# Graph attention layer: the first two tiles of the table stage go part by part of W, and loads and casts are reordered

### What does this kernel compute?

```python
h_all = jnp.einsum('nf,rof->rno', x, W).reshape(R, N, H, D)   # N=3125, F=256, R=8, H=8, D=32
h_src = h_all[edge_type, src]                                  # E=50000 edges, sorted by dst
h_dst = h_all[edge_type, dst]
s = (h_src * attn_src).sum(-1) + (h_dst * attn_dst).sum(-1)    # (E, H)
s = where(s > 0, s, 0.2 * s)
amax = maximum(segment_max(s, dst), 0)
w = exp(s - amax[dst]);  w = w / (segment_sum(w, dst) + 1e-12)[dst]
y = segment_sum(h_src * w[..., None], dst).reshape(N, H * D)
out = layernorm(x + y)
```

### What was edited?

Tiles 0 and 1 are computed chunk by chunk: chunk 0 of both, then chunk 1 of both, and so on, in eight PSUM banks (tile 0 in psH, tile 1 in psX and psE). The first part of W goes first on ScalarE's queue and the second on SyncE's; x of two tiles comes in the first load; the attention vectors, the edges and the later loads of x and W wait for the fourth part of W. Thirteen matmuls on ones precede the work instead of nine. ScalarE casts x of tile n+2 after the first chunk of tile n instead of after the fourth, and the last part of W after chunk 2 of tile 1. VectorE's order check moves behind the second pair of products, and the low part of the score weights ahead of its final reduction. TensorE computes the 256 head columns of the tails of tiles 0 and 1 ahead of its wait for the score weights, and the 128 score columns after it. The edge index is turned at tiles 10 and 11 instead of 9 and 10.

```diff
+FIRST = 2
-WARM = 9
+WARM = 13
...
-        INDEX_AT, TURN_AT, ENDS_AT = (9, 10), 13, 14
+        INDEX_AT, TURN_AT, ENDS_AT = (10, 11), 13, 14
...
+        def kept(n, c):
+            return FIRST * c + n + 1 if n < FIRST else 4 * n + c + 1
+        def bank_of(n, c):
+            return (psX + psE)[c] if n == 1 else psH[c]
...
-            sp.dma_start(xf[:, 0, 0, :, :]..., xT[0, :, 0, :, :]...).then_inc(xt_in[0], 16)
-            sp.dma_start(Wf[:, 0:HCOLS], WT[:, 0:HCOLS]).then_inc(w_in[0], 16)
-            load_W(1)
-            load_W(3)
+            sp.dma_start(xf[:, 0, 0:FIRST, :, :]..., xT[0, :, 0:FIRST, :, :]...).then_inc(xt_in[0], 16)
+            sp.dma_start(Wf[:, HCOLS:2 * HCOLS], WT[:, HCOLS:2 * HCOLS]).then_inc(w_in[1], 16)
+            load_W(2)
+            sp.dma_start(xf[:, 0, FIRST:XG, :, :]..., xT[0, :, FIRST:XG, :, :]...).then_inc(xt_in[1], 16)
+            sp.wait_ge(w_in[4], 16)
+            for a, v in enumerate((attn_src, attn_dst)):
+                sp.dma_start(attn_b[:, a, :], v...to_broadcast([P, F])).then_inc(attn_in, 16)
             sp.wait_ge(pads, 2)
             load_edges(dstE, dst, dst_in)
...
-            sp.dma_start(xf[:, 0, 1:XG, :, :]..., xT[0, :, 1:XG, :, :]...).then_inc(xt_in[1], 16)
             load_W(4)
             load_xT(1)
...
# tensor
-                if n >= 1:
-                    pe.wait_ge(h_out, (n - 1) * 4 + c + 1)
-                terms(psH[c][:, 0:HCOLS], n, cols_of(c)).then_inc(h_mm, 1)
+                if n >= FIRST:
+                    pe.wait_ge(h_out, kept(0 if n == FIRST else n - 1, c))
+                terms(bank_of(n, c)[:, 0:HCOLS], n, cols_of(c)).then_inc(h_mm, 1)
...
-            for n in range(EARLY):
+            for c in range(4):
+                for n in range(FIRST):
+                    chunk(n, c)
+            for n in range(FIRST, EARLY):
                 for c in range(4):
                     chunk(n, c)
-                if n == 2:
-                    test_order()
+            pe.wait_ge(wt_lo, 10)
+            pe.wait_ge(h_out, 4 * FIRST)
+            for n in range(2):
+                terms(psE[n][:, 0:SCOL - ACOL], n, slice(ACOL, SCOL))
+            test_order()
             pe.wait_ge(ws_lo, 1)
-            pe.wait_ge(wt_lo, 10)
-            for n in range(EARLY):
+            for n in range(2):
+                terms(psE[n][:, SCOL - ACOL:WCOLS - ACOL], n, slice(SCOL, WCOLS)).then_inc(sc_mm, 1)
+            for n in range(2, EARLY):
                 chunk_tail(n)
...
# scalar
-            act.dma_start(Wf[:, HCOLS:2 * HCOLS], WT[:, HCOLS:2 * HCOLS]).then_inc(w_in[1], 16)
-            act.dma_start(Wf[:, raw_of(2)], WT[:, raw_of(2)]).then_inc(w_in[3], 16)
-            for a, v in enumerate((attn_src, attn_dst)):
-                act.dma_start(attn_b[:, a, :], v...to_broadcast([P, F])).then_inc(attn_in, 16)
+            act.dma_start(Wf[:, 0:HCOLS], WT[:, 0:HCOLS]).then_inc(w_in[0], 16)
+            for c in (1, 3):
+                act.dma_start(Wf[:, raw_of(c)], WT[:, raw_of(c)]).then_inc(w_in[c + 1], 16)
...
             keep_x(0)
             keep_W(0)
+            keep_x(1)
             keep_W(1)
-            for n in range(EARLY):
+            keep_W(2)
+            keep_chunk(0, 0)
+            keep_W(3)
+            keep_chunk(1, 0)
+            keep_x(2)
+            keep_chunk(0, 1)
+            keep_chunk(1, 1)
+            keep_x(3)
+            keep_chunk(0, 2)
+            keep_chunk(1, 2)
+            keep_W(4)
+            keep_chunk(0, 3)
+            keep_chunk(1, 3)
+            for n in range(FIRST, EARLY):
                 keep_chunk(n, 0)
-                if n == 0:
-                    keep_W(2)
+                keep_x(n + 2)
                 keep_chunk(n, 1)
-                if n == 0:
-                    keep_W(3)
+                keep_chunk(n, 2)
                 if n == EARLY - 1:
                     act.wait_ge(wsc_made, 18)
                     nc.scalar.copy(WS[0][:, :, SCOL:WCOLS], wsc...).then_inc(ws_hi, 1)
-                keep_chunk(n, 2)
-                if n == 0:
-                    keep_x(1)
                 keep_chunk(n, 3)
-                keep_x(n + 2)
-                if n == 1:
-                    keep_W(4)
...
# vector
             low_x(0)
-            for c in range(4):
+            low_W(0)
+            low_x(1)
+            for c in range(1, 4):
                 low_W(c)
-            low_x(1)
-            (wait for dst; three instructions of the order check)
             low_x(2)
...
                 for a in range(2):
                     score_columns(c, a)
+                if c == 1:
+                    (wait for dst; three instructions of the order check)
                 low_x(c + 3)
+            (wait for ws_hi; WS[1] of the score columns)
             dve.wait_ge(bad_mm, 1)
             v.tensor_reduce(unsorted[:, :], psX[1][0:1, 256:258], axis=AXX, op=ALU.max).then_inc(flag_steps, 1)
-            (wait for ws_hi; WS[1] of the score columns)
```

More of the change, by code:

```diff
@@ L335, in load_W @@
                 sp.dma_start(Wf[:, raw_of(c)], WT[:, raw_of(c)]).then_inc(w_in[c + 1], 16)
-            sp.dma_start(xf[:, 0, 0, :, :].rearrange("p k n -> p (k n)"), xT[0, :, 0, :, :].rearrange("p k n -> p (k n)")).then_inc(xt_in[0], 16)
-            sp.dma_start(Wf[:, 0:HCOLS], WT[:, 0:HCOLS]).then_inc(w_in[0], 16)
-            load_W(1)
-            load_W(3)
+            sp.dma_start(xf[:, 0, 0:FIRST, :, :].rearrange("p j k n -> p (j k n)"), xT[0, :, 0:FIRST, :, :].rearrange("p j k n -> p (j k n)")).then_inc(xt_in[0], 16)
+            sp.dma_start(Wf[:, HCOLS:2 * HCOLS], WT[:, HCOLS:2 * HCOLS]).then_inc(w_in[1], 16)
+            load_W(2)
+            sp.dma_start(xf[:, 0, FIRST:XG, :, :].rearrange("p j k n -> p (j k n)"), xT[0, :, FIRST:XG, :, :].rearrange("p j k n -> p (j k n)")).then_inc(xt_in[1], 16)
+            sp.wait_ge(w_in[4], 16)
+            for a, v in enumerate((attn_src, attn_dst)):
+                sp.dma_start(attn_b[:, a, :], v.rearrange("(o h) d -> o (h d)", o=1).to_broadcast([P, F])).then_inc(attn_in, 16)
             sp.wait_ge(pads, 2)
@@ L344, in _ @@
             sp.dma_start(nxt[SPRAY:FULL, :], dst[FULL * 2 * GE:FULL * 2 * GE + 2].rearrange("(g e) -> g e", g=1)).then_inc(dst_in, 16)
-            sp.dma_start(xf[:, 0, 1:XG, :, :].rearrange("p j k n -> p (j k n)"), xT[0, :, 1:XG, :, :].rearrange("p j k n -> p (j k n)")).then_inc(xt_in[1], 16)
             load_W(4)
@@ L359, in store_table @@
                 for c in (4,) if n < WINDOWS - 1 else (2, 4):
-                    sp.wait_ge(h_out, 4 * n + c)
+                    sp.wait_ge(h_out, max(4 * n + c, 4 * FIRST))
                     rs = slice(0, R) if n < WINDOWS - 1 else slice(2 * c - 4, 2 * c)
@@ L602, in terms @@
                     for m, (xp, wp) in enumerate(HI_LO):
-                        if n == 0 and m < 2 and cols.start < SCOL and cols.stop <= SCOL:
+                        if n == 0 and m < 2 and cols.stop <= ACOL:
                             pe.wait_ge((wt_hi, wt_lo)[m], 2 * (cols.start // HCOLS) + k + 1)
@@ L796, in _ @@
         def _(act):
-            act.dma_start(Wf[:, HCOLS:2 * HCOLS], WT[:, HCOLS:2 * HCOLS]).then_inc(w_in[1], 16)
-            act.dma_start(Wf[:, raw_of(2)], WT[:, raw_of(2)]).then_inc(w_in[3], 16)
-            for a, v in enumerate((attn_src, attn_dst)):
-                act.dma_start(attn_b[:, a, :], v.rearrange("(o h) d -> o (h d)", o=1).to_broadcast([P, F])).then_inc(attn_in, 16)
+            act.dma_start(Wf[:, 0:HCOLS], WT[:, 0:HCOLS]).then_inc(w_in[0], 16)
+            for c in (1, 3):
+                act.dma_start(Wf[:, raw_of(c)], WT[:, raw_of(c)]).then_inc(w_in[c + 1], 16)
             def keep_W(c):
@@ L807, in keep_x @@
             def keep_x(n):
-                act.wait_ge(xt_in[0 if n == 0 else n // XG + 1], 16)
+                act.wait_ge(xt_in[0 if n < FIRST else n // XG + 1], 16)
                 if n >= XH:
-                    act.wait_ge(h_mm, 4 * (n - XH) + 4)
+                    act.wait_ge(h_mm, max(4 * (n - XH) + 4, 4 * FIRST))
                     act.wait_ge(sc_mm, n - XH + 1)
@@ L823, in keep_chunk @@
             def keep_chunk(n, c):
-                act.wait_ge(h_mm, n * 4 + c + 1)
+                act.wait_ge(h_mm, kept(n, c))
                 nc.scalar.copy(rows_of(n)[:, 2 * c:2 * c + 2, 0:PART].rearrange("p r (h d) -> p r h d", h=MAIN)[:, :, :, 0:D],
-                               psH[c][:, 0:HCOLS].rearrange("p (r h d) -> p r h d", r=2, h=MAIN)).then_inc(h_out, 1)
+                               bank_of(n, c)[:, 0:HCOLS].rearrange("p (r h d) -> p r h d", r=2, h=MAIN)).then_inc(h_out, 1)
             keep_x(0)
             keep_W(0)
+            keep_x(1)
             keep_W(1)
-            for n in range(EARLY):
+            keep_W(2)
[12 more added lines that the diff above has]
+            for n in range(FIRST, EARLY):
                 keep_chunk(n, 0)
-                if n == 0:
-                    keep_W(2)
+                keep_x(n + 2)
```

(13 more changed lines are left out.)

### Where does the old version spend its time?

One profiled execution on the slowest core, in us unless ns is written; L12 is line 12 of the kernel. 1 busy time (PEld: TensorE's weight loads), 2 busy tenths in 40 slices (PEclk: granted clock), 3 DMA queues, 4 the chain that ended last, 5 costly groups with the idle time before them and its releaser, 6 DMA issues.

```text
span 718.5 us, 13003 instructions
## 1 busy us (share of the span) xinstructions
PE 555.8 (77%) x2807; PEld 399.6 (56%) x2807; DVE 513.6 (71%) x1450; ACT 351.6 (49%) x1177; POOL 414.2 (58%) x465
## 2 busy tenths in 40 slices
PE   7989999994577878777878777877877777778570
PEld 5978899993244555455555545554554545445340
DVE  5955323111568778978898987898789788788885
ACT  4543445545035455536555546454564554645432
POOL 0000100003777777777777777777777777777792
PEclk9999999997559999999999999999999999999886
DMA  7049879975657766767666666677766777664113
GB/s 238 1 197 351 285 273 302 340 289 160 185 148 191 195 169 173 198 182 197 177 177 195 191 192 178 169 192 187 195 176 172 187 191 195 187 162 116 24 51 128
DMA packets 76258, 134.96 MB, mean 188 GB/s; under 512 B 43752, under 2 KB 51085, under 8 KB 73010
## 3 DMA queue, kind: packets, MB, share of 16 engines
q1 hardware_dynamic: 55908, 77.14, 33.4%
q0 software_dynamic: 19168, 55.52, 30.1%
q10 hardware_dynamic: 1104, 1.47, 0.7%
HBM read 100.97 MB, written 33.11 MB: 187 GB/s over the span
## 4 chain that ended last, share of the span: by engine, by line
POOL 32%; issue 25%; PE 20%; DMA 12%; DVE 6%; POOLq 2%; ACT 1%; SPq 1%; DVEq 0%; ACTq 0%
POOL G L540 32%; PE psH L605 14%; DMA G<-table,idx 8%; PE psE L605 3%; DMA xf<-in_xT 3%; PE psH L755 2%; POOLq L536 2%; DVE M L1322 1%; DVE st L1366 1%; DVE accW L1341 1%; DMA table<-hbuf 0%; ACT xres L942 0%; DVE xlo L974 0%; PE psE L723 0%; DVE mv L1369 0%
## 5 line engine op out<-in xcount | busy, mean ns | idle before, releaser
L540 POOL DMA_INDIRECT G<-table,idx x392 | 375.6, 958 | 203.4 <-issue 112.7
L755 PE MATMUL psH<-M,onehot 128*128 128x264 f32 x880 | 256.3, 421 | 69.2 <-DVE M L1322 68.3
L755 PEld LDWEIGHTS psH<-M,onehot 128*128 128x128 f32 x880 | 165.1, 202 | 119.4 <-issue 54.1
L865 ACT ACTIVATE apart<-iota_f,negslot 128x128 f32<-128x128 f32 x440 | 151.9, 393 | 6.7 <-DMA table<-hbuf 3.0
L1322 DVE TENSOR_TENSOR M<-G,psH 128x528 f32<-128x528 f32 x220 | 151.5, 696 | 0.8 <-PE psH L746 0.8
L1341 DVE TENSOR_TENSOR accW<-psH,accW 128x264 f32 x220 | 94.6, 430 | 34.4 <-PE psH L755 24.7
L873 ACT ACTIVATE onehot<-apart 128x256 f32<-128x256 f32 x220 | 88.2, 401 | 7.0 <-PE psH L755 6.9
L905 ACT COPY ssx<-G 128x16 f32 x220 | 29.9, 204 | 109.1 <-POOLq L531 92.0
L605 PE MATMUL psH<-WSh,xh 128*128 128x448 f32 x200 | 74.5, 373 | 3.2 <-ACT WSh L805 2.0
L825 ACT COPY hbuf<-psH 128x448 f32<-128x448 f32 x92 | 49.1, 536 | 52.8 <-PE psH L605 52.8
L605 PE MATMUL psH<-WSl,xh 128*128 128x448 f32 x200 | 74.4, 372 | 0.3 <-DVE WSl L970 0.2
(11 more groups left out here) (181 smaller groups left out, 569.9 us busy)
## 6 DMA issues: line engine op xcount, KB each, us to landing
table<-hbuf SPq DMA_DIRECT2D x22, 1088.0 KB, 5.9
drow<-dst_d SPq DMA_DIRECT2D x22, 640.0 KB, 6.1
sdw<-sdst_d SPq DMA_DIRECT2D x220, 48.0 KB
typ<-typ_d SPq DMA_DIRECT2D x44, 160.0 KB, 6.0
G<-table,idx POOLq DMA_INDIRECT x392
msk<-mask_d SPq DMA_DIRECT2D x22, 160.0 KB
xres<-in_x SPq DMA_DIRECT2D x6, 512.0 KB
xf<-in_xT SPq DMA_DIRECT2D x4, 640.0 KB, 9.9
```

The source lines that it names most:

```text
L540: nc.gpsimd.indirect_dma_start(G[:, g % RING, t, :], None, table, bass.IndirectOffsetOnAxis(ap=idx[:, g, t:t + 1], axis=0)).then_inc(gath[ ...
L755: mm = nc.tensor.matmul(psP[s % 2][:, 0:ROW], onehot[:, s % HOTS, t, :], M[:, s % MSGS, t, :], start=t == 0, stop=t == T - 1)
L865: a_ = nc.scalar.activation(apart[:, s % 2, t, :], iota_f[:, :], ACT.Abs, bias=negslot[:, s, t:t + 1])
```

### What were the times without the change?

| what | value |
|---|---|
| median of 3 timed runs | 719.6 us (718.83 to 721.07) |
| profiled execution | 720.32 us, span 718.5 us |
| table stage, up to the first gather | about 172 us |
| TensorE busy over the span | 555.8 us (77%) |
| VectorE, ScalarE, GpSimd busy | 513.6, 351.6, 414.2 us |
| mean granted TensorE clock | 0.926 |

### What happened to the run time?

New time over old: 0.9909, so faster.

The changed kernel takes 714.63 us (median of 4 runs, 714.34 to 715.07) against 719.48 us (718.83 to 721.07, the three runs given above and a fourth): 4.85 us less. The ratio of the runs is 0.9909 with a 95% interval of 0.9889 to 0.9929; the two medians themselves divide to 0.9933, just above that interval, so the gain is certain and its size less so. The profiled execution took 714.49 us, span 712.9 us. The gather stage now starts at 168.55 us instead of 172.28, so the table stage is 3.73 us shorter.

What follows compares the result with a forecast made beforehand. It took TensorE's pace in the opening and table stage, and DMA's load of x behind the table stores, as bounds. Gains of 3.7 + 1.1 = 4.8 us gave 719.6 - 4.8 = 714.8 us, 8 in 10 between 712.3 and 717.8.

Steps and rivals of the forecast that it cites:

- the two effects it summed: Table stage up to the gather: 3.7 us gained at 71 us, plus 1.1 us from turning the index a tile later.
- The opening: Up to the sixth tile: tiles 0 and 1 end near 17.5 instead of 20.4 us, all six near 37.5, not 40.6.
- the fear that the parts of W arrive no sooner: Rival: waits only move, W's parts come no sooner, stores fill DMA; about 719.5 us; chance of within 0.3% 0.12.
- The score weights: After the six tiles: ready at 38.5 to 39 us, with VectorE standing less for casts, first table row about 4 us earlier.
- The load of x behind the stores: Tiles 10 to 14: lands only as much sooner as the table stores begin, near 66.5 instead of 70.3 us.
- The stand for that load: Near 71 us: the 0.65 us stand for the load of x grows to about 2 us.
- the gain of 3.7 us at 71 us: Table stage: what remains of the earlier start at 71 us, after the stand for the load of x.
- The index: Before the gather: turning the index a tile later removes the 1.06 us wait for idxE, counted as 1.1 us.

### Why was the prediction right, and where a step of it missed?

It said 714.8 us, range 712.3 to 717.8; 714.63 was measured. Direction, place and the two effects it summed were right, but not every term: it put all 4.8 us ahead of the gather, and 3.73 us are there.

**The main cause, two parts.** The table stage ends 3.73 us sooner because the index is turned a tile later and because the score weights, and with them the table stores and the load queued behind them, come some 3 us sooner. Each is worth about 2 us of the time.

First, the index. In the kernel before, the load of x for tiles 10 to 14 ended at 70.3 us, VectorE then made xlo for tile 10, other work and at last idxE, and TensorE stood 1.06 us for idxE ahead of the turn at 76.16 us. Turned later, the turn no longer hangs on that load. With the index alone put back the kernel took 716.84 us instead of 714.63 and the 1.06 us wait was there again; with the later index alone the old kernel took 717.15 us. By the start of the gather the index is worth about 1.3 us in both.

Second, the score weights are ready 3.0 us sooner, at 39.5 instead of 42.5 us, and the first table store goes out 3.1 us sooner. VectorE no longer stands for casts of x: 0.26, 0.32, 0.73 and 0.42 us between its products and 1.64 us behind them in the kernel before, 3.4 us in all. With the casts alone put back the kernel took 717.05 us and started the gather 1.0 us later than the changed one; with the casts sooner alone the old kernel took 717.42 us and started it 2.2 us sooner than before. With the casts put back only the last wait returned (1.21 us), so the new opening also removes the four between the products.

The opening with two tiles per part of W, the order of the loads and the thirteen matmuls were not undone by themselves. The two parts done alone multiply to 0.9969 x 0.9968 = 0.9937; the whole change is at 0.9909 (0.9889 to 0.9929) by its ratio and at 0.9933 by its medians, which leaves them 0 to 0.5%. Two pairs of kernels that differ mainly in them show little. The changed kernel with the index put back and the old one with the casts sooner both start the gather at 170.09 us. The changed kernel with the casts put back starts it at 169.59 us and the old one with the later index at 170.45, and their medians are 717.05 and 717.15 us. The trace of the kernel before was also slow in its opening: with nothing but the index moved, TensorE was ready for the score weights at 40.09 instead of 40.60 us. So some 0.5 us of the 3.73 may be that one trace's.

**The opening: right.** Forecast were tiles 0 and 1 done near 17.5 and all six near 37.5 us; the matmuls show 16.7 and 36.5, so the fear that the parts of W arrive no sooner did not come true. But TensorE filled 1.4 us with the first tail columns and then stood 1.30 us for the score weights, so at most part of this gain was passed on.

**The score weights: nearly right, one gate missed.** 38.5 to 39 us was forecast, 39.5 measured. The waits for casts went as said. Overlooked was that the attention vectors' load now waits for W's fourth part: it landed at 16.25 us, and VectorE stood 3.27 us for it. Issued ahead of that wait, it let the products start at 12.8 us, and TensorE's wait for the score weights vanished.

**The load of x behind the stores: the mechanism right.** The first table store was to go out about 4 us sooner and the load to land near 66.5 us; 3.1 us and 67.3 us came out. Eight kernels were traced, these two and six variants. In the seven where the cast of tile 10 waited for that load, it came 25.6 to 25.9 us after the first table store was issued, whatever else was changed. The load itself was issued 12.2 us behind that store in the kernel before and 13.7 us behind it in the changed one, and that made no difference. Between 43 and 45 us the stores move 418 GB/s. The Trainium skill, "DMA: Bandwidth & Descriptors", in "Queues, rings and completion order", says that each DMA engine takes a ring's descriptors in the order of the ring. By that, a load issued behind seven table stores from the same queue waits for nearly all of them, and the traces agree with their constant 25.6 to 25.9 us.

**The stand for that load: wrong.** It was to grow from 0.65 to about 2 us. It went to nothing, since TensorE came later than forecast. After the first score-weight matmul it lost 1.02 us to the order check's answer and 1.3 us to a clock that fell to 0.50: thirty tail matmuls took 7.19 us, 5.89 before. So tile 6 started 1.5 us sooner than before (49.3 instead of 50.8 us), though part of the tails was done ahead, while the load landed 3.0 us sooner. That is the term of the sum that was too large: the gain of 3.7 us at 71 us came out at 2.4 us, as TensorE was done with tile 9's chunks at 72.74 instead of 75.10 us. In the two variants of the changed kernel in which the clock stayed at 1.00 there, with the index put back and with the attention vectors issued early, TensorE stood for the load again, but only 0.30 and 0.53 us.

**The index: right in the wait, short in the sum.** 1.1 us was forecast and 1.06 us is the wait; the turns and tails around it took 0.3 us less as well. The forecast saw a wait of its own; it is the tail of the wait for x. So 2.4 + 1.06 + 0.3 us make the 3.73 us that reached the gather, and not 3.7 + 1.1.

**The last 1.1 us: open.** The gather starts 3.73 us sooner and the median is 4.85 us lower. Span less gather start, the length of the untouched stage, was 546.2 us before and 544.4 us after, and 544.6 to 547.1 us in the six variants, in no order with when it starts, one trace each. With the order check's answer formed ahead of the score weights the gather started 1.0 us sooner still and the time stayed (714.75 us). Of the 4.85 us, then, 3.7 are shown; the rest lies in a stage whose length varied by more than that from trace to trace. That the forecast came within 0.2 us is luck to that extent: ahead of the gather it was 1.1 us too high, and the unexplained 1.1 us filled the gap.

### What carries over to other kernels?

When several engines feed one step, ask which comes last after the change, and after it: here TensorE's 4.1 us gain ended in a 1.30 us stand, as the score weights hung on VectorE, that on a cast queue, and then on a small load held back to favour big ones. A consumer placed just behind a shared wait can inherit it: the index turn at tile 9 came 5.87 us behind the cast that waited for the load, and one tile further on it had no wait left. Forecast from two constraints, the engine's own pace and the transfer that starts with the first store, and take the later; a gain on one is cut off by the other.

### What did the runs show of the hardware?

TensorE's clock after short stands did not follow from how long they were. These are windows of one microsecond, the changed kernel first and the same kernel with the index back second; both had stood 1.30 and then about 1.0 us ahead of them. The columns are stretch, length, busy time of TensorE, its weight loads, VectorE, ScalarE and GpSimd, granted clock, DMA share and GB/s.

```profile
43.00:44.00 1.00, 1.00 (x5) 1.00 (x4) 0.11 (x1) 0.00 (x0) 0.00 (x0) 0.50 1.03 418
44.00:45.00 1.00, 1.00 (x5) 1.00 (x4) 0.00 (x0) 0.60 (x3) 0.00 (x0) 0.50 1.00 418
```

```profile
43.00:44.00 1.00, 0.88 (x5) 0.91 (x6) 0.86 (x6) 0.03 (x1) 0.00 (x0) 1.00 0.67 279
44.00:45.00 1.00, 1.00 (x8) 1.00 (x7) 0.13 (x1) 0.54 (x3) 0.00 (x0) 1.00 1.03 418
```

The first is at the lower level, 1.2 GHz (384 columns start every 0.32 us), the second at 2.4 GHz (every 0.17 to 0.18 us), with the same instructions up to there. The Trainium skill, "TensorE: Matmul & The Clock Gate", in "Wait — 56ns, not 53.3ns?", gives the spacing as columns over 1.2 GHz when slow, and over 2.4 GHz plus about 2.5 ns when fast. An estimate by that page of the Trainium skill is 0.320 and 0.163 us: the trace agrees for the slow level and is some 0.01 us longer at the fast one. The kernel before stood 1.95 us at 42.55 us and kept 1.00. In the opening it stood 2.01 us and then had 0.62 from 7.0 to 11.5 us, while with the casts sooner alone it stood 1.49 us there and kept 1.00. With only the index later it stood 1.41 us there; the granted clock in the row is 1.00, but matmuls of 448 columns started 0.37 us apart until 10.4 us, as at 0.50 in the kernel before, and mostly 0.20 to 0.21 us apart after that. So the distance between starts is worth a look beside the clock's column. The drop behind the score weights costs 1.1 to 1.3 us (thirty matmuls in 6.97 to 7.19 instead of 5.85 to 5.90 us) and comes and goes between kernels that do not differ in that stretch.

The opening also moves by itself. The attention vectors, issued in the same place in four kernels, let VectorE's first product start between 16.07 and 17.28 us, and in the three of them with the casts sooner the score weights followed between 39.40 and 40.55 us.
